# 32-bit products in place of three 16-bit ones in the recurrent rounds of a hybrid transformer kernel

### What does this kernel compute?

```python
def rec(x):                                   # gated linear recurrence
    x = x @ W_in + b_in
    gate_x, gate_a = sigmoid(x @ W_gx + b_gx), sigmoid(x @ W_ga + b_ga)
    log_a = -8.0 * gate_a * softplus(a_param)
    a, scale = exp(log_a), sqrt(1.0 - exp(2.0 * log_a))
    h = scan(lambda h, t: a[t] * h + scale[t] * gate_x[t] * x[t])
    return h @ W_out + b_out
def ffn(x):                                   # channel mixing; x_prev is x shifted by one token
    xr, xk = mu_r * x + (1 - mu_r) * x_prev, mu_k * x + (1 - mu_k) * x_prev
    return sigmoid(xr @ W_r.T) * (square(relu(xk @ W_k.T)) @ W_v.T)
x = x + rec(layernorm(x))
x = x + ffn(layernorm(x))
x = x + attention(layernorm(x))               # 16 heads of 16, relative positions in a window of 128
x = x + ffn(layernorm(x))
```

### What does the change do?

In `Project` the products with W_in, W_out and the channel mixing's three weights take 32-bit operands, one matmul for each block instead of three on halves, and the splits ahead of them are gone. The gates (W_gx, W_ga) and Wq, Wk, Wv keep the halves, and so does the second channel mixing in `Finish`, for which the mixing's weights are still split at the start. The mixing's 32-bit weights move to the other arena. `act_k` gains a wait for the product with W_v of the unit before, and `dve_mix` a wait for its own earlier writes.

```diff
+WHOLE = ("out", "in")
+def feature_major_whole(pe, banks, w, x, ready, free, wait, outs=range(NF)):
+    wait()
+    for o in outs:
+        free(o)
+        for f in range(NF):
+            mm = pe.matmul(banks[o][:], w[:, f, o * P:(o + 1) * P], x[:, f, :], start=(f == 0), stop=(f == NF - 1))
+        mm.then_inc(ready, 1)
+
+def token_major_whole(pe, banks, w, x, ready, free, wait):
+    wait()
+    for h in range(2):
+        free(h)
+        for t in (2 * h, 2 * h + 1):
+            for f in range(NF):
+                mm = pe.matmul(banks[h][:, (t % 2) * D:(t % 2 + 1) * D], x[:, f, t * P:(t + 1) * P], w[:, f, :],
+                               start=(f == 0 and t % 2 == 0), stop=(f == NF - 1), skip_group_check=True)
+        mm.then_inc(ready, 1)
...
 Ffn.dve_mix
-        for dst, mu in ((self.xk, self.w["mu_k"]), (self.xr, self.w["mu_r"])):
-            if dst is self.xr:
-                wait_pos(dve, self.lo_done, u * 2)
+        for n, dst, mu in ((0, self.xk, self.w["mu_k"]), (1, self.xr, self.w["mu_r"])):
+            if self.whole:
+                wait_pos(dve, (self.k_ready, self.r_ready)[n], u * 2)
+            else:
+                wait_pos(dve, self.lo_done, (u - self.first) * 2 - 1 + n)
...
 Ffn.pe_k (pe_r and pe_v alike; pe_v waits for ka_done)
+        if self.whole:
+            feature_major_whole(pe, banks or self.k_banks, self.w["wk"], self.xk, self.k_ready, free,
+                                lambda: pe.wait_ge(self.mixed, u * 2 * NF + NF))
...
 Ffn.act_k
+        if self.whole:
+            wait_pos(act, self.v_ready, u * 2)
...
 Project.pool_round
         if on[1]:
-            ffn.pool_low(pool, u - 1, 0)
-            ffn.pool_low(pool, u - 1, 1)
             ffn.pool_square(pool, u - 1)
...
-        if on[1]:
-            ffn.pool_low(pool, u - 1, 2)
         yield
-        if on[0]:
+        if on[0] and "out" not in WHOLE:
             pool.wait_ge(self.h_hi, u + 1)
             pool.tensor_tensor(self.h2[:, 1], self.hh[c][:], self.h2[:, 0], ALU.subtract).then_inc(self.h_lo, 1)
...
 Project.act_round
-        if on[1]:
-            ffn.act_high(act, u - 1, 0)
-            ffn.act_high(act, u - 1, 1)
...
-        if on[1]:
-            ffn.act_high(act, u - 1, 2)
...
-            act.activation(self.h2[:, 0], self.hh[c][:], ACT.Identity).then_inc(self.h_hi, 1)
+            if "out" not in WHOLE:
+                act.activation(self.h2[:, 0], self.hh[c][:], ACT.Identity).then_inc(self.h_hi, 1)
...
 Project.dve_round
-        if nxt >= 1:
+        if nxt >= 1 and "in" not in WHOLE:
             self.ln1.dve_low(dve, u + 1, bank[2:4], self.lnt)
...
 Project.pe_round
+            if "in" in WHOLE:
+                feature_major_whole(pe, bank[2:4], w["W_in"], self.lnt, self.xin_ready, nothing,
+                                    lambda: pe.wait_ge(self.ln1.tr_copied, u * NF + NF))
...
+            if "out" in WHOLE:
+                token_major_whole(pe, bank[6:8], w["W_out"], self.hh[c], self.y_ready, free_y,
+                                  lambda: pe.wait_ge(self.h_done, u * NF + NF))
```

More of the change, by code:

```diff
@@ L216, with __init__ @@
 class Ffn:
-    def __init__(self, w, kept):
+    def __init__(self, w, kept, whole, first=0):
         norm, sems = kept
-        self.w, self.ln = w, Norm(norm)
+        self.w, self.ln, self.whole, self.first = w, Norm(norm), whole, first
         (self.hi_done, self.lo_done, self.ka_hi, self.ka_lo, self.zeroed, self.before_set, self.diff_done, self.mixed,
@@ L238, in lay_out @@
         self.xt = [first.sb([P, NF, CH + 1]) for _ in range(2)]
-        self.diff, self.xk = first.sb([P, NF, CH]), first.sb([P, NF, CH])
-        self.xr = second.sb([P, NF, CH])
+        self.diff, xk = first.sb([P, NF, CH]), first.sb([P, NF, CH])
         self.tr, self.rv = second.sb([P, NT, D]), second.sb([P, NT, D])
-        self.kr = self.ka = second.sb([P, NF, CH])
-        self.xk2, self.xr2, self.ka2 = [second.sb([P, 2, NF, CH], F16) for _ in range(3)]
+        self.xk, self.xr, self.ka = xk, second.sb([P, NF, CH]), second.sb([P, NF, CH])
+        if not self.whole:
+            self.xk2, self.xr2, self.ka2 = [second.sb([P, 2, NF, CH], F16) for _ in range(3)]
     def dve_zero_before(self, dve):
@@ L283, in pool_low @@
         if n < 2:
-            pool.wait_ge(self.hi_done, u * 2 + n + 1)
+            pool.wait_ge(self.hi_done, (u - self.first) * 2 + n + 1)
         else:
-            pool.wait_ge(self.ka_hi, u + 1)
+            pool.wait_ge(self.ka_hi, u - self.first + 1)
         pool.tensor_tensor(dst[:, 1], src[:], dst[:, 0], ALU.subtract)\
@@ L290, in waits @@
     def waits(self, pe, u, n):
+        u -= self.first
         if n == 2:
@@ L296, in pe_k @@
     def pe_k(self, pe, u, free, banks=None):
-        feature_major(pe, banks or self.k_banks, self.w["wk"], self.xk2, self.k_ready, free, *self.waits(pe, u, 0))
-    def pe_r(self, pe, u, free):
-        token_major(pe, self.r_banks, self.w["wr"], self.xr2, self.r_ready, free, *self.waits(pe, u, 1))
+        if self.whole:
+            feature_major_whole(pe, banks or self.k_banks, self.w["wk"], self.xk, self.k_ready, free,
+                                lambda: pe.wait_ge(self.mixed, u * 2 * NF + NF))
+        else:
+            feature_major(pe, banks or self.k_banks, self.w["wk"], self.xk2, self.k_ready, free, *self.waits(pe, u, 0))
+    def pe_r(self, pe, u, free):
+        if self.whole:
+            token_major_whole(pe, self.r_banks, self.w["wr"], self.xr, self.r_ready, free,
+                              lambda: pe.wait_ge(self.mixed, u * 2 * NF + 2 * NF))
+        else:
+            token_major(pe, self.r_banks, self.w["wr"], self.xr2, self.r_ready, free, *self.waits(pe, u, 1))
     def act_k(self, act, u, banks=None):
+        if self.whole:
+            wait_pos(act, self.v_ready, u * 2)
         for o in range(NF):
             act.wait_ge(self.k_ready, u * NF + o + 1)
-            act.activation(self.kr[:, o, :], (banks or self.k_banks)[o][:], ACT.Relu).then_inc(self.k_done, 1)
+            act.activation(self.ka[:, o, :], (banks or self.k_banks)[o][:], ACT.Relu).then_inc(self.k_done, 1)
     def act_r(self, act, u):
@@ L319, in pool_square @@
             pool.wait_ge(self.k_done, u * NF + o + 1)
-            pool.tensor_tensor(self.ka[:, o, :], self.kr[:, o, :], self.kr[:, o, :], ALU.mult)\
-                .then_inc(self.ka_done, 1)
+            ka = self.ka[:, o, :]
+            pool.tensor_tensor(ka, ka, ka, ALU.mult).then_inc(self.ka_done, 1)
     def pe_v(self, pe, u, free):
-        token_major(pe, self.v_banks, self.w["wv"], self.ka2, self.v_ready, free, *self.waits(pe, u, 2))
+        if self.whole:
+            token_major_whole(pe, self.v_banks, self.w["wv"], self.ka, self.v_ready, free,
+                              lambda: pe.wait_ge(self.ka_done, u * NF + NF))
+        else:
+            token_major(pe, self.v_banks, self.w["wv"], self.ka2, self.v_ready, free, *self.waits(pe, u, 2))
     def dve_out(self, dve, u, x):
@@ L397 @@
 class Chip:
-    SPLIT = ["W_in", "W_gx", "W_ga", "W_out", "ffn_wk", "ffn_wr", "ffn_wv", "Wq", "Wk", "Wv"]
+    GROUPS = {"in": ["W_in"], "gates": ["W_gx", "W_ga"], "out": ["W_out"], "ffn": ["ffn_wk", "ffn_wr", "ffn_wv"],
+              "qkv": ["Wq", "Wk", "Wv"]}
+    WEIGHTS = sum(GROUPS.values(), [])
+    SPLIT = [n for g, ns in GROUPS.items() if g not in WHOLE for n in ns]
     VECS = ["b_in", "b_gx", "b_ga", "a_param", "mu_r", "mu_k", "bq", "bk"]
@@ L454, in __init__ @@
         self.xl = [early.sb([P, NT, D]) for _ in range(2)]
-        self.lnt, self.xin2, self.h2 = [early.sb([P, 2, NF, CH], F16) for _ in range(3)]
+        self.lnt = early.sb([P, NF, CH]) if "in" in WHOLE else early.sb([P, 2, NF, CH], F16)
+        if "gates" not in WHOLE:
+            self.xin2 = early.sb([P, 2, NF, CH], F16)
+        if "out" not in WHOLE:
+            self.h2 = early.sb([P, 2, NF, CH], F16)
         self.xin, self.tgx, self.tga, self.aa, self.zz = [early.sb([P, NF, CH]) for _ in range(5)]
@@ L461, in __init__ @@
         for n in ("W_in", "W_gx", "W_ga", "W_out"):
-            self.w[n] = early.sb([P, 2, NF, D], F16)
-        self.w32 = {n: early.sb([P, NF, D]) for n in Chip.SPLIT}
+            self.w[n] = early.sb([P, 2, NF, D], F16) if n in Chip.SPLIT else early.sb([P, NF, D])
+        self.w32 = {n: early.sb([P, NF, D]) for n in Chip.SPLIT if n not in Chip.GROUPS["ffn"]}
         late.lay_out_anew()
-        chip.ffn.lay_out(late, late)
+        self.w32.update((n, late.sb([P, NF, D])) for n in Chip.GROUPS["ffn"])
+        self.ffn = Ffn({"wr": self.w32["ffn_wr"], "wk": self.w32["ffn_wk"], "wv": self.w32["ffn_wv"],
+                        "mu_r": chip.v["mu_r"], "mu_k": chip.v["mu_k"]}, chip.ffn_kept, True)
+        self.ffn.lay_out(late, late)
         self.ln3.lay_out(late)
         for n in ("Wq", "Wk", "Wv"):
-            self.w[n] = late.sb([P, 2, NF, D], F16)
-        self.lt = late.sb([P, 2, NF, CH], F16)
```

(89 more changed lines are left out.)

79 lines of the change are left out of this document (44 added, 35 removed).

### What did one profiled run look like?

The page is one execution under the profiler, slowest core; times in us unless marked ns, Lnnn a source line. Parts: engine busy times, 40 slices in busy tenths (PEclk is TensorE's granted clock), DMA queues, the critical chain, the costliest instruction groups (busy, mean ns, idle before and its releaser), DMA issues.

```text
span 756.8 us, 14013 instructions; the slowest of 8 cores (746.7 to 756.8 us)
## 1 busy us (share of the span) xinstructions
PE 648.5 (86%) x4720; PEld 300.0 (40%) x4720; DVE 593.8 (78%) x1660; ACT 466.4 (62%) x591; POOL 293.3 (39%) x364
## 2 busy tenths in 40 slices
PE   2357678793778899999999999999999999999865
PEld 1134345353432344443444344444344434343534
DVE  3676969958387788888888888888888888884884
ACT  3736345371522377777777777777777777678451
POOL 2435244253652234344343434334344444212440
PEclk9879989796965899999999999999999999999987
DMA  7401000102298897887787787777787678500011
GB/s 193 137 3 57 1 28 31 58 31 95 75 262 234 231 260 190 244 227 199 230 244 206 214 244 200 228 226 222 209 239 219 191 242 219 171 1 1 1 57 55
DMA packets 100908, 116.79 MB, mean 154 GB/s; under 512 B 8736, under 2 KB 94052, under 8 KB 100836
## 3 DMA queue, kind: packets, MB, share of 16 engines
q1 hardware_dynamic: 100836, 115.90, 53.9%
HBM read 69.42 MB, written 46.40 MB: 153 GB/s over the span
## 4 chain that ended last, share of the span: by engine, by line
PE 63%; DVE 20%; ACT 5%; issue 5%; POOL 4%; DMA 1%; DVEq 0%; ACTq 0%; POOLq 0%
PE o_bank L1451 17%; PE st L1399 11%; PE mx_bank L1388 8%; PE st L1411 6%; PE tab_bank L1388 5%; PE st L126 3%; PE mx_bank L1429 3%; DVE parts L1316 3%; DVE late L191 2%; POOL late L287 2%; DVE biased L1313 2%; DVE res L336 1%; ACT late L278 1%; PE st L200 1%; DVE ln_stats L174 1%
## 5 line engine op out<-in xcount | busy, mean ns | idle before, releaser
L1259 ACT ACTIVATE late<-st 128x1024 f32<-128x1024 f32 x256 | 260.1, 1025 | 89.3 <-PE st L1411 86.1
L1316 DVE TENSOR_REDUCE parts<-mx_bank 128x1 f32<-128x512 f32 (+3 forms) x321 | 159.4, 505 | 27.4 <-PE mx_bank L1388 27.2
L1223 POOL TENSOR_TENSOR early<-early 128x256 f32<-128x256 f32 x128 | 78.9, 617 | 255.5 <-ACT early L1241 255.2
L1411 PE MATMUL st<-early 55*128 55x128 f16 (+3 forms) x896 | 157.0, 288 | 0.0
L1451 PE MATMUL o_bank<-late,early 128*32 128x512 f32 x1024 | 136.4, 604 | 0.6 <-issue 0.5
L1388 PE MATMUL mx_bank<-early 55*128 55x512 f16 (+3 forms) x435 | 117.7, 334 | 5.5 <-DVE parts L1316 5.1
L1316 DVE TENSOR_REDUCE parts<-tab_bank 128x1 f32<-128x512 f32 (+2 forms) x191 | 95.1, 498 | 7.0 <-PE tab_bank L1388 6.9
L1226 POOL TENSOR_TENSOR early<-early 128x256 f32<-128x256 f32 x128 | 94.1, 735 | 10.0
L1399 PE MATMUL st<-ident,early 128*128 128x128 f32 x484 | 85.9, 281 | 1.4 <-ACT late L1259 0.8
L1388 PE MATMUL tab_bank<-early 55*128 55x512 f16 (+3 forms) x269 | 75.3, 327 | 4.1 <-DVE parts L1316 3.7
L1399 PEld LDWEIGHTS st<-ident,early 128*128 128x128 f32 x484 | 56.4, 141 | 33.5 <-issue 21.7
(11 more groups left out here) (176 smaller groups left out, 981.7 us busy)
## 6 DMA issues: line engine op xcount, KB each, us to landing
early<-scr_tab SPq DMA_DIRECT2D x88, 384.0 KB, 4.8
scr_tab<-early SPq DMA_DIRECT2D x128, 256.0 KB, 3.4
late<-scr_tab SPq DMA_DIRECT2D x40, 384.0 KB, 4.9
early<-scr_k SPq DMA_DIRECT2D x96, 64.0 KB, 3.7
scr_v<-late SPq DMA_DIRECT2D x4, 1024.0 KB, 5.2
early<-scr_v SPq DMA_DIRECT2D x16, 256.0 KB, 5.0
early<-in_x SPq DMA_DIRECT2D x4, 512.0 KB, 5.6
scr_tab<-early SPq DMA_DIRECT2D x2, 1024.0 KB, 7.3
```

What stands on the lines that cost most here:

```text
L1223: pool.tensor_tensor(self.step[:], self.above[:].unsqueeze(1).to_broadcast([P, HP, P]), tail[:, :, P - 1:P].to_broadcast([P, HP, P]), ALU. ...
L1259: act.activation(self.pt[:, s % PTS, :], self.chip.st[s % 2][:], ACT.Exp).then_inc(self.exp_done, 1)
L1316: dve.tensor_reduce(dst[:, kh:kh + 1], cols(far), AX_X, ALU.max, negate=True).then_inc(self.mx_done, 1)
L1411: mm = pe.matmul(st[:, hh * CH + ta * P:hh * CH + tb * P].rearrange("p (t c) -> p t c", c=P), k[r0:r0 + ROWS, v, jt * P:(jt + 1) * P], q[r ...
```

### How long did it take before?

| | |
|---|---|
| time, median of 3 (lowest to highest) | 756.87 us (756.52 to 768.1) |
| the profiled execution's own time | 758.62 us |
| its span on the slowest core | 756.8 us (8 cores: 746.7 to 756.8) |
| mean granted TensorE clock, 8 cores | 0.932 to 0.937 |
| busy: TensorE, VectorE, ScalarE, GpSimd | 648.5, 593.8, 466.4, 293.3 us |
| TensorE matmul records | 4,720 |

### Faster or slower?

The edit saved 2.8% of the run time.

The changed kernel takes 736.17 us (735.12 to 737.1, 4 runs) against 757.55 us before in the same comparison: a ratio of 0.9722, 95% interval 0.9698 to 0.9746. It is 21 us faster, by 2.8%.

What follows compares the result with a forecast made beforehand. No engine full in the first 220 us; a ScalarE, VectorE and GpSimd chain sets the pace. Savings of 5 to 6, about 1 and 1 to 2 us make some 8: 756.9 - 8.4 = 748.5 us, range 738 to 759.

Steps and rivals of the forecast that it cites:

- The step that failed: Rounds 2 and 3: TensorE nearly full, so 8.6 us of splits and squares leaving the chain net only about 1 us.
- The start and the rounds 0 and 1: Where TensorE has slack: 5 to 6 us less, from 1.29 us and one or two conversions each.
- ScalarE's conversions: Splits of xk, xr and squares, removed per round: 0.95 us on ScalarE on the chain in one round.
- The round of the last mixing beside the first attention steps: Where the last mixing meets the first attention steps: saves 1 to 2 us.
- The longer matmuls: Five products a round: 32-bit instead of 16-bit adds 0.7 to 1.4 us each, 3.5 to 7 us of TensorE.
- The strongest way to the other side: TensorE alone paces rounds 2 to 4 at low clock: 15 products add 21 us against 8 us saved, 770 us.

### Why was the prediction wrong?

The measured time, 736.17 us, is below the predicted range of 738 to 759 us: 21 us faster where 8 were forecast. The main cause of the gain is that the splits (a conversion to the high half on ScalarE, a subtraction for the low half on GpSimd) no longer run. With all these conversions and subtractions put back on a tile that nobody reads, and no wait of TensorE for them, the rounds 1 to 3 of the recurrence take 125.4 us instead of 113.3; before the change they took 126.8. In round 4 it is that TensorE no longer waits for them: with the splits back the round took 30.76 us without these waits and 36.18 us with them, on cores of a high clock.

- **The step that failed** is that in the rounds 2 and 3 TensorE is nearly full, so that the splits and squares that leave the chain would mostly be given back to longer matmuls and to the chain behind, for about 1 us net. These rounds gained 6.25 us (43.84 to 39.91 and 41.21 to 38.89). With each 32-bit matmul replaced by three 16-bit ones, and no splits, they are only 0.97 us shorter still. That run began both rounds at a lower clock; behind TensorE's first products, which are the same in both, the longer matmuls cost 2.4 us, 1.6 of them in round 3. That is what they gave back there. TensorE's 35.38 busy of 40 us was read as its limit, but in those 40 us VectorE was busy for 33.67 as well, and the busy time of overlapping matmuls did not show which of the two the stage waits for.

- **The clock at which a round begins** was left out of that step, and 1.5 of the 6.25 us came with it. TensorE's transposes and first two products of the rounds 2 and 3, which the change leaves alone, took 16.87 us in sum before and 15.35 after; in round 3 their granted clock was 0.77 before and 0.90 after, as means over the cores. Before the change round 3 took 39.57 us on the core that began it at 1.00, and 41.95 on one that began it at 0.68; after it 38.22 us on one that began it at 1.00. Ahead of round 3 TensorE was idle for 3.4 to 3.5 us before, for at most 0.26 us after and again for 3.5 us with the short matmuls, so the longer matmuls may have paid part of their cost back; since one core began at 1.00 behind such a gap, that is not shown.

- **The start and the rounds 0 and 1** were to gain 5 to 6 us, one low half and one or two conversions each. They gained 8.0, of which 7.3 in round 1. The missing term is what the splits did to instructions that the change does not touch. Beside GpSimd's subtraction of 2.12 us the input norm on VectorE took 3.18 us instead of 1.38, and the add to the residual 3.16 instead of 1.23. With two such subtractions put back alone the norm was at 3.18 us again; the kernel took 739.27 us, and the rounds 1 to 3 grew by 2.5 us. The Trainium skill states this in "SBUF — State Buffer", section "Who interferes with whom": VectorE and GpSimd share one pair of ports as an exclusive lock, and a VectorE instruction with two inputs in SBUF, or a tensor-scalar in a two-port mode, is blocked while a GpSimd instruction that reads SBUF has it. The traces agree, also in the exception: with the subtraction put back beside it, the multiply with one operand in PSUM still took 1.26 us.

- **ScalarE's conversions** were counted by their own duration, 1.06 us. Their cost was their place in the order: they wait for VectorE's mix, and the gate's tanh and exp stood behind them, so VectorE waited 3.89 us for the exp in round 1 instead of 0.35. With the four conversions put back alone the kernel took 740.4 us, and the rounds 1 to 3 grew by 3.3 us. The two causes together give 12.1 us, more than one by one (with four subtractions alone 6.2 us, four conversions alone 3.3). Why they add to more was not tried; a stretch of VectorE can hide in a wait for ScalarE, as 1.36 us of the norm's did in round 1, and the clock at which the rounds begin differs between these runs.

- **The round of the last mixing beside the first attention steps**, round 4, was to gain 1 to 2 us and gained 3.8. Here the gain is TensorE's wait: the splits cost nothing while TensorE does not wait for them, and 5.4 us when it does. It is also where the longer matmuls cost most, 2.2 us net, since the round's chain is now TensorE alone for 24 of its 31 us.

- **The longer matmuls** were put at 0.7 to 1.4 us a product and measured at 0.83 us at the full clock (3.45 against 2.62 us). The two sizes behind that estimate, 4.9 and 4.2 us, came from 32-bit matmuls of another shape and from a stretch of mixed clock, so that their difference came out near is in part luck. It is 16.6 us over the 20 products; TensorE's busy time rose by only 6.5 us, and 6.9 us reached the attention's first product. The Trainium skill, "FP8 and Floating Point Precision", section "TensorE Precision Notes", gives four passes for a true 32-bit product; the trace agrees, since a matmul of 256 columns takes 3.45 / 8 = 0.43 us in 32 bits and 2.62 / 24 = 0.11 us in 16.

- **The strongest way to the other side**, TensorE alone pacing the rounds 2 to 4 with 21 us of longer matmuls, did not come about: those rounds gained 10.0 us. In the rounds 1 to 4 of one core the granted clock was 0.83 to 0.91 before and 0.88 to 0.94 after.

What is not shown by a run of its own: VectorE's low half of W_in's input, 1.3 us a round, and the two weight splits at the start were not put back.

### What carries over to other kernels?

That nobody waits for a helper instruction on an idle engine does not make it free: look at the durations of the same instructions of the neighbouring engine with and without it beside them, and at what stands behind it in its own program order. Before counting a longer matmul against a shorter preparation, find out which engine carries that stage in program order; the busy time of overlapping matmuls did not say so here. And expect a different answer in each stage: here the same splits cost by running in three rounds, and by being waited for in the fourth.

### What did the runs show of the hardware?

A GpSimd subtraction of 128x1024 (2.12 us) stretches VectorE's instructions beside it by nearly its own length: 1.80 us on four tensor-scalars of 128x256, 1.93 us on a 128x1024 instruction with two SBUF inputs. Started while the subtraction ran, each of these ended 1.1 us after it, with 3.18 and 3.16 us, and with 2.08 us where the subtraction was half done. A multiply with one operand in PSUM stayed at 1.26 us beside it. The subtraction is stretched itself at times: with four subtractions put back, one took 3.05 us. The changed kernel still has such a pair: at the end of round 1 on one core the four tensor-scalars of the mixing's norm took 3.41 us beside GpSimd's add of the output bias, which took 3.42; at the end of round 0 the same four took 1.37.

The granted clock of the same kernel can differ by core in one round. With all splits back and no waits, round 4 took 30.5 to 31.4 us on the four cores where its clock was 0.88 to 0.89 and 35.4 to 35.9 us on the four where it was 0.74 to 0.77; what set the lower clock was not found.
